# Score maxima of two attention layers: one 128-row matmul per PSUM bank against two row-group matmuls into a bank pair, with new orders on all engines

## The chip, the cores and the metric

One core of a Trainium2 chip. The metric is device microseconds of one execution: 1703.42 us before the change (median of 3 runs, 1701.65 to 1704.16).

## What is computed

Two cross-attention layers over `x` (4 x 2048 x 512, float32) with 154 context rows per batch element. Layer 0 has 16 heads of 32, RMS norms and a residual; layer 1 has 8 heads of 16, a residual and a feed-forward part.

```python
# layer 0: query = x, context = ctx_1024
Q, K, V = rmsnorm(query, g_q) @ Wq, rmsnorm(context, g_c) @ Wk, rmsnorm(context, g_c) @ Wv
attn = softmax(einsum("bhqd,bhkd->bhqk", Q, K) * scale)      # 16 heads
x = rmsnorm(query + (attn @ V) @ Wo, g_out)
# layer 1: Q = x, K = V = ctx_1024
attn = softmax(einsum("bqhd,bkhd->bhqk", Q @ W_q, K @ W_k) * scale)   # 8 heads
X = Q + (attn @ (V @ W_v)) @ W_o
out = relu(X @ w1.T + b1) @ w2.T + b2 + X
```

## The kernel before

**Tiles and stages.** The 8192 query rows are cut into 16 tiles of 512. Each tile goes through three stages: `f` (norm, query projection, score maxima of layer 0), `a` (scores, exponentials, values, output projection and norm of layer 0) and `b` (all of layer 1). One turn of the loop runs `f` of tile i+2, `a` of tile i+1 and `b` of tile i together; all five engines follow orders that are written out by hand in their `step` functions, and wait for each other by semaphores that count named steps (`PE_F`, `DVE_B` and so on). A preamble of some 150 us makes keys, values and masks of the four batch elements and writes them to HBM as two images, which are loaded again when the batch element changes (`load_image0`, `load_image1`, `load_blocks0`).

**The maxima.** The softmax needs each row's largest score per head. A maximum unit (`max_unit`, L1341; in layer 1 `max_unit1`, L1427) multiplies 128 query rows by a block-diagonal key matrix: 128 rows of the array, 308 columns, which are the scores of two heads. VectorE then takes the two maxima (`maxima` L966, `maxima1` L1031). A tile has 32 such units in `f` and 16 in `b`. Each stage has two PSUM banks, which all its steps take in turn (`RING_F`, `RING_A`, `RING_B`), so that TensorE can fill one bank while VectorE reads the other. At the end the maxima are transposed (`max_transpose` L1348), negated on ScalarE (`neg_max`) and sent to row 96 of the stacked queries (`stack_max0`).

**The end of a turn.** TensorE ends a turn with `ffn_out` (L1243, weights W2) in four parts f0 to f3, four transposes of the normed rows (`x2_transpose` L1410) and the max transpose, with maximum units between them; the next turn begins with `query1`, which waits for the last `x2_lo` (L1017) of VectorE. VectorE's `residual_out` (L1081) turns f0 to f3 into `outb`, which has two buffers: f2 may only be written when the store of f0 has landed, f3 when that of f1 has. ScalarE's `x2_evac` (L677, L678) begins once f3 has been read.

**SyncE** issues all DMAs in one order: `keep_x` (copy of the input tile, L453), `load_x`, `load_xt`, the 12 transfers of `stack0` (L431, queries re-laid for the scores), three output stores (L444), `stack_max0` (L440), the fourth store. `stack0` waits for both halves of the split query (`qh3` of ScalarE, `ql3` of VectorE) before its first transfer.

Of the kernel before, what the change touches and what calls it, by code (L numbers as in the profile page):

```python
# [80 lines left out]
def order_qm():  # L81

    return ["q0", "q1"] + [n for m in range(2, G0) for n in nums("m{}", 8 * m - 8)[8 * m - 16:] + [f"q{m}"]] \
        + nums("m{}", 32)[16:]


def order_scores():
# [3 lines left out]
    for g in range(G0 - 1):  # L91
# [16 lines left out]
              + ["ql0", "ql1"] + nums("mx{}", 8) + ["ql2"] + nums("mx{}", 16)[8:] + ["ql3"] + nums("mx{}", 32)[16:])  # L108
# [10 lines left out]
PE_B = Steps(["q"] + nums("m{}", 16) + ["mt"]  # L119
# [4 lines left out]
DVE_B = Steps(["ql"] + nums("mx{}", 16) + ["od0", "rc0", "on0", "od1", "rc1", "on1", "ot", "ol"]  # L124
# [5 lines left out]
def in_turn(units, banks):  # L130
    return [(u, banks[i % len(banks)]) for i, u in enumerate(units)]
# [3 lines left out]
RING_F = in_turn(PE_F.names, (0, 1))  # L135
READER_F = {"xb": ("dve", f"xn{C - 1}"), **{f"q{m}": ("dve", f"ql{m}") for m in range(G0)},
            **{f"m{n}": ("dve", f"mx{n}") for n in range(32)}, "mt": ("act", "negm")}
RING_A = in_turn([n for n in PE_A.names if n[0] not in "wv"], (0, 1))
# [3 lines left out]
RING_B = in_turn(["q"] + nums("m{}", 16) + ["mt"] + [n for g in range(G1) for n in [f"r{g}"] + nums(f"s{g}" + "{}", 4)] \  # L142
    + nums("xo{}", C) + nums("h{}", C) + nums("f{}", C), (0, 1))
READER_B = {"q": ("dve", "ql"), **{f"m{n}": ("dve", f"mx{n}") for n in range(16)}, "mt": ("act", "negm"),
# [7 lines left out]
def bank_before(ring, unit):  # L152

    same = [u for u, bank in ring if bank == dict(ring)[unit]]
    k = same.index(unit)
    return (same[k - 1], 0) if k else (same[-1], 1)


def bank_f(unit):
    return dict(RING_F)[unit]  # L160


def bank_a(unit):
    return dict(RING_A)[unit]


def bank_b(unit):
    return dict(RING_B)[unit]

# [20 lines left out]
def build(nc, x, xt, ctxt, mask, mask_col, wq, wk, wv, wo, gq, gc, gout, wq1, wk1, wv1, wo1, w1t, b1, w2t, b2, out):  # L190
    stack = ExitStack()
    with stack:
# [87 lines left out]
        psum = [stack.enter_context(nc.psum_tensor(f"bank{i}", [P, T], F32)) for i in range(8)]  # L280
# [32 lines left out]
        def stack_keys(copy, j):  # L313
# [3 lines left out]
            return copy(Kblk[32 * j:32 * j + 32, :, j * SK:(j + 1) * SK], KTs[32 * j:32 * j + 32, 0, :, 0:SK])  # L317
# [12 lines left out]
        def _(sp):  # L330
# [57 lines left out]

            def load_image1(b_):
                if not static_first(b_):  # L390
# [3 lines left out]
            def load_blocks0(f):  # L394

                if not static_first(f):
                    sp.wait_ge(pe_f, PE_F.upto(f - 1, "m31"))
# [3 lines left out]
            def load_image0(a):  # L401

                if not static_first(a):
# [4 lines left out]
            def stack1(b_):  # L408

                lo, hi = value(DVE_B.upto(b_, "ql")), value(ACT_B.upto(b_, "qh"))  # L410
                if not static_first(b_):
                    used = value(PE_B.upto(b_ - 1, "r1"))
                    sp.wait_ge(pe_b, used)
                sp.wait_ge(dve_b, lo)
                sp.wait_ge(act_b, hi)
                for piece, part in enumerate((0, 0, 1)):
                    for j in range(4):
                        sp.dma_start(Q1st[32 * piece:32 * piece + 32, j, :],
                                     Q1s[32 * j:32 * j + 32, part, :]).then_inc(stack1_in, 16)

            def stack0(f):

                hi, lo = value(ACT_F.upto(f, "qh3")), value(DVE_F.upto(f, "ql3"))
                if not static_first(f):
# [1356 lines left out]
```

## Time and profile before

| what | value |
|---|---|
| median of 3 runs | 1703.42 us (1701.65 to 1704.16) |
| profiled execution, its own time | 1703.38 us |
| its span (first to last instruction) | 1701.7 us, so 1.7 us lie around it |
| PE busy | 1467.8 us, 86% |
| DVE busy | 1113.6 us, 65% |
| ACT busy | 678.9 us, 40% |
| POOL busy | 305.2 us, 18% |
| mean granted TensorE clock | 0.914 |

PE is TensorE's matmuls, DVE VectorE, ACT ScalarE, POOL GpSimd, SP SyncE. A busy share is an average over the preamble, the steady turns and both ends. Matmuls overlap in the records (the next starts before the one ahead has ended), so what one costs on TensorE is the distance from its start to the next one's start.

### The profile page before, as it was taken

The page shows a single profiled execution, that of the slowest core. Times are in us where ns is not written, and L with a number is a line of the kernel's source. Part 1 is how long each engine was busy: PE and PEld are TensorE (multiplying, and loading weights), DVE is VectorE, ACT ScalarE, POOL GpSimd, SP SyncE. Part 2 cuts the span into 40 slices and gives each one's busy share as a digit, 9 for nine tenths or more (in the row PEclk, how much of TensorE's full clock was granted, in tenths as well). Part 3 has the DMA queues.
Part 4 walks back from the last instruction along what each step waited for, and adds up shares of the span by engine and source line. Part 5 has one row for each costly group of instructions (what it writes and reads, how often), then busy time and mean ns, then how long its engine had stood idle before and what let it go on. Part 6 is the DMA issues. An engine that isn't in the chain of part 4 may idle for free.

```text
span 1701.7 us, 26793 instructions
## 1 busy us (share of the span) xinstructions
PE 1467.8 (86%) x8208; PEld 613.6 (36%) x8208; DVE 1113.6 (65%) x2284; ACT 678.9 (40%) x1325; POOL 305.2 (18%) x292
## 2 busy tenths in 40 slices
PE   3454598989898999989898989899998989898978
PEld 2342132433334242434343333434342434333322
DVE  8885564857576676758585756667665857675644
ACT  2213335444343526253534434352625444443422
POOL 0001021212121212212121112121211212121201
PEclk9666697989898999999898989999998999999988
DMA  5315204140505041312305050404141130403010
GB/s 195 130 69 200 63 23 121 41 106 1 140 20 148 23 130 37 101 44 82 78 31 140 0 162 5 136 9 129 31 113 57 66 101 25 121 0 96 2 35 25
DMA packets 77564, 129.16 MB, mean 76 GB/s; under 512 B 11764, under 2 KB 44404, under 8 KB 74460
## 3 DMA queue, kind: packets, MB, share of 16 engines
q1 hardware_dynamic: 77532, 128.76, 25.7%
q8 instruction: 17, 0.28, 0.1%
q14 instruction: 15, 0.12, 0.0%
HBM read 52.91 MB, written 27.18 MB: 47 GB/s over the span
## 4 chain that ended last, share of the span: by engine, by line
PE 56%; issue 11%; DMA 11%; DVE 9%; SPq 7%; ACT 3%; POOL 1%; DVEq 0%; ACTq 0%; POOLq 0%
PE bank L1243 26%; SPq L431 6%; DMA out<-outb 5%; PE bank L1365 4%; PE bank L1377 4%; PE bank L1381 4%; PE bank L1393 4%; DMA xres<-xin 3%; DVE mx L966 3%; PE bank L1427 2%; DMA img<-image 2%; PE bank L1341 2%; PE bank L1464 2%; PE bank L1410 2%; PE bank L1444 2%
## 5 line engine op out<-in xcount | busy, mean ns | idle before, releaser
L966 DVE TENSOR_REDUCE mx<-bank 128x2 f32<-128x308 f32 x512 | 231.1, 472 | 61.9 <-PE bank L1341 57.1
L1243 PE MATMUL bank<-WO,AO 128*128 128x512 f16 x768 | 197.2, 379 | 3.2 <-POOL AO L554 3.1
L1243 PE MATMUL bank<-AT,WQ 128*128 128x512 f16 x768 | 187.4, 386 | 2.9 <-POOL AT L550 2.8
L1341 PE MATMUL bank<-img,Qs 128*128 128x308 f16 x512 | 146.7, 306 | 45.2 <-DVE mx L966 38.2
L1031 DVE TENSOR_REDUCE mx<-bank 128x2 f32<-128x308 f32 x256 | 112.0, 474 | 106.1 <-PE bank L1427 104.9
L1243 PE MATMUL bank<-XS,W 128*128 128x512 f16 x768 | 179.0, 380 | 0.6 <-DVE XS L1068 0.6
L1243 PE MATMUL bank<-HS,W 128*128 128x512 f16 x768 | 177.0, 379 | 0.1
L651 ACT ACTIVATE Pr<-bank 128x512 f32<-128x512 f32 x256 | 141.9, 594 | 83.8 <-PE bank L1365 82.7
L558 POOL TENSOR_TENSOR ry<-msy,mhalf 128x1 f32<-128x1 f32 x64 | 63.3, 988 | 617.9 <-DVE msy L1007 617.9
L677 ACT ACTIVATE XT<-bank 128x512 f32<-128x512 f32 x64 | 38.2, 597 | 235.2 <-DVE outb L1081 200.3
L698 ACT ACTIVATE Pr<-bank 128x512 f32<-128x512 f32 x160 | 88.6, 595 | 101.0 <-PE bank L1449 69.3
L554 POOL TENSOR_TENSOR AO<-ybuf,AO 128x512 f16<-128x512 f32 x64 | 81.9, 1300 | 192.3 <-ACT AO L665 192.3
L1081 DVE SCALAR_TENSOR_TENSOR outb<-bank,XT 128x512 f32<-128x512 f32 x64 | 44.1, 689 | 107.1 <-DMA out<-outb 55.9
L1243 PEld LDWEIGHTS bank<-AT,WQ 128*128 128x128 f16 x768 | 74.5, 99 | 102.1 <-issue 17.2
L550 POOL TENSOR_TENSOR AT<-xt_in,AT 128x512 f16<-128x512 f32 x64 | 73.0, 1164 | 197.8 <-ACT AT L632 197.8
L638 ACT ACTIVATE Qs<-bank 128x512 f16<-128x512 f32 x64 | 38.1, 595 | 175.3 <-PE bank L1243 175.3
L1243 PEld LDWEIGHTS bank<-WO,AO 128*128 128x128 f16 x768 | 73.2, 98 | 95.2 <-issue 17.6
L1243 PEld LDWEIGHTS bank<-XS,W 128*128 128x128 f16 x768 | 75.1, 98 | 86.1 <-DVE XS L1068 1.4
L1243 PEld LDWEIGHTS bank<-HS,W 128*128 128x128 f16 x768 | 75.0, 98 | 82.9 <-DVE HS L1074 3.7
L1365 PE MATMUL bank<-Qst,img 97*128 97x512 f16 x256 | 96.5, 411 | 1.4 <-ACT Pr L659 0.2
L1341 PEld LDWEIGHTS bank<-img,Qs 128*128 128x128 f16 x512 | 51.0, 100 | 115.9 <-DVE mx L966 58.5
L974 DVE COPY ybuf<-bank 128x512 f32<-128x512 f32 x64 | 44.1, 689 | 66.8 <-PE bank L1381 66.8
(185 smaller groups left out, 2252.1 us busy)
## 6 DMA issues: line engine op xcount, KB each, us to landing
Qst<-Qs SPq DMA_DIRECT2D x192, 128.0 KB, 7.8
xin<-x SPq DMA_DIRECT2D x16, 1024.0 KB, 5.2
xt_in<-xt SPq DMA_DIRECT2D x16, 1024.0 KB, 8.3
xres<-xin SPq DMA_DIRECT2D x16, 1024.0 KB, 4.6
out<-outb SPq DMA_DIRECT2D x64, 256.0 KB, 2.1
image<-img SPq DMA_DIRECT2D x4, 1656.0 KB, 5.4
Q1st<-Q1s SPq DMA_DIRECT2D x192, 32.0 KB, 1.8
img<-image SPq DMA_DIRECT2D x4, 1040.0 KB, 5.5
```

The costliest lines, as they stand in the source:

```text
L431: sp.dma_start(Qst[32 * piece:32 * piece + 32, j::4, :], Qs[32 * j:32 * j + 32, part, :, :]).then_inc(stack0_in, 16)
L550: pool.tensor_tensor(AT[:, 1, c, :], xt_in[:, c, :], AT[:, 0, c, :], ALU.subtract).then_inc(pool_f, 1)
L554: pool.tensor_tensor(AO[:, 1, m, :], Ou[:, m, :], AO[:, 0, m, :], ALU.subtract).then_inc(pool_a, 1)
L651: act.activation(Pr[:, 4 * (g % 2) + j, :], ring_a[bank_a(f"s{g}{j}")][:, :], ACT.Exp).then_inc(act_a, 1)
L698: act.activation(Pr[:, slot, :], ring_b[bank_b(unit)][:, :], ACT.Exp).then_inc(act_b, 1)
L966: dve.tensor_reduce(mx[:, s, 4 * m + 2 * half:4 * m + 2 * half + 2], ring_f[bank_f(f"m{n}")][:, 0:UNIT].rearrange("p (h k) -> p h k", h=2) ...
L1031: dve.tensor_reduce(mx1[:, s, j::4], ring_b[bank_b(f"m{n}")][:, 0:UNIT].rearrange("p (h k) -> p h k", h=2), AX.X, ALU.max).then_inc(dve_b, 1)
L1243: ins = pe.matmul(dst, lhs(p, c), rhs(q, c), start=c == 0 and n == 0, stop=c == chunks - 1 and n == len(PASSES) - 1)
L1341: pe.matmul(bank[:, 0:UNIT], Qs[:, 0, m, s * P:(s + 1) * P], Kblk[:, m, half * UNIT:(half + 1) * UNIT], start=True, stop=True).then_inc(pe ...
L1365: pe.matmul(bank[:, :], Kst[0:97, 4 * g + j, 0:KM], Qst[0:97, 4 * g + j, :], start=True, stop=True).then_inc(pe_a, 1)
L1377: pe.matmul(bank_o[32 * j:32 * j + 32, :], V0[:, h * D0:(h + 1) * D0], Pr[:, 4 * (g % 2) + j, :], start=True, stop=False)
L1381: ins = pe.matmul(bank_o[32 * q:32 * q + 32, :], V0r[rows, q * D0:(q + 1) * D0], Pr[rows, 8 + q, :], start=False, stop=True)
```

## The change

A maximum unit becomes two matmuls that use different rows of the array: in layer 0 rows 0 to 63 and 64 to 127, in layer 1 two neighbouring groups of 32 rows. Each has 308 columns and writes its own bank of the stage's pair; one VectorE instruction takes the four maxima from both banks. There are half as many units (16 and 8 a tile), and a unit now takes both banks of its stage. The key blocks lose their zero halves, so that the images in HBM shrink, and layer 1's blocks are made by one copy instead of eight multiplications. The orders of all five engines are written anew; on SyncE `stack0` and `stack1` are issued in pieces, each with its own wait.

```diff
-K0_ST, K0_BLK, K0_V, K0_VR, K0_E, K0_ER = H0 * KA, G0 * 4 * SK, 2 * D, 2 * 4 * D0, 2 * 4 * 32, 2 * 32
+K0_ST, K0_BLK, K0_V, K0_VR, K0_E, K0_ER = H0 * KA, G0 * UNIT, 2 * D, 2 * 4 * D0, 2 * 4 * 32, 2 * 32
-K1_ST, K1_BLK, K1_V, K1_VR = H1 * KA, H1 * SK, 2 * H1 * 32, 2 * G1 * P
+K1_ST, K1_BLK, K1_V, K1_VR = H1 * KA, UNIT, 2 * H1 * 32, 2 * G1 * P
...
+def in_turn(units):
+
+    taken, i = [], 0
+    for u in units:
+        taken.append((u, (0, 1) if is_max(u) else (i % 2,)))
+        i += 0 if is_max(u) else 1
+    return taken
...
-            def stack0(f):
-
-                hi, lo = value(ACT_F.upto(f, "qh3")), value(DVE_F.upto(f, "ql3"))
...
+            def stack0(f, piece):
+
+                part = (0, 0, 1)[piece]
+                split = value(DVE_F.upto(f, "ql3") if part else ACT_F.upto(f, "qh3"))
...
+                sp.wait_ge(dve_f if part else act_f, split)
+                for j in range(4):
+                    sp.dma_start(Qst[32 * piece:32 * piece + 32, j::4, :],
+                                 Qs[32 * j:32 * j + 32, part, :, :]).then_inc(stack0_in, 16)
...
-                        for h in range(H1):
-                            ins = dve.tensor_scalar(K1blk[:, h * SK:(h + 1) * SK], KTs1[:, 0, 0, 0:SK], sel[:, h:h + 1],
-                                                    None, ALU.mult)
-                        ins.then_inc(pre_dve, 1)
+                        dve.tensor_copy(K1blk.rearrange("p (a k) -> p a k", a=2), KTs1[:, 0, 1:3, 0:SK]).then_inc(pre_dve, 1)
...
-                dve.tensor_reduce(mx[:, s, 4 * m + 2 * half:4 * m + 2 * half + 2],
-                                  ring_f[bank_f(f"m{n}")][:, 0:UNIT].rearrange("p (h k) -> p h k", h=2),
+                dve.tensor_reduce(mx[:, s, 4 * m:4 * m + 4].rearrange("p (b h) -> p b h", b=2),
+                                  pairs[0][:, :, 0:UNIT].rearrange("p b (h k) -> p b h k", h=2),
                                   AX.X, ALU.max).then_inc(dve_f, 1)
...
-                pe.matmul(bank[:, 0:UNIT], Qs[:, 0, m, s * P:(s + 1) * P], Kblk[:, m, half * UNIT:(half + 1) * UNIT],
-                          start=True, stop=True).then_inc(pe_f, 1)
+                for half in range(2):
+                    rows = slice(64 * half, 64 * half + 64)
+                    ins = pe.matmul(ring_f[half][:, 0:UNIT], Qs[rows, 0, m, s * P:(s + 1) * P], Kblk[rows, m, :],
+                                    start=True, stop=True)
+                ins.then_inc(pe_f, 1)
...
-                pe.matmul(bank[:, 0:UNIT], Q1s[:, 0, s * P:(s + 1) * P], K1blk[:, j * UNIT:(j + 1) * UNIT],
-                          start=True, stop=True).then_inc(pe_b, 1)
+                for half in range(2):
+                    rows = slice(64 * two + 32 * half, 64 * two + 32 * half + 32)
+                    ins = pe.matmul(ring_b[half][:, 0:UNIT], Q1s[rows, 0, s * P:(s + 1) * P], K1blk[rows, :],
+                                    start=True, stop=True)
+                ins.then_inc(pe_b, 1)
```

TensorE in the second half of a turn, where the hidden layer of `b` (XS with W1) runs and the maximum units of `f` (img0 with Qs) stand between its pieces. Before:

```order
L1243 MATMUL bank4<-XS,W1 128x512 x6
L1243 MATMUL bank0<-AT,WQ 128x512 x3
L1341 MATMUL bank1<-img0,Qs 128x308
L1243 MATMUL bank5<-XS,W1 128x512 x9
L1341 MATMUL bank0<-img0,Qs 128x308
L1243 MATMUL bank5<-XS,W1 128x512 x3
L1341 MATMUL bank1<-img0,Qs 128x308
L1243 MATMUL bank4<-XS,W1 128x512 x3
L1341 MATMUL bank0<-img0,Qs 128x308
```

And with the change (`pair0` holds the two banks of `f`, `pair2` those of `b`):

```order
L1268 MATMUL pair2<-XS,W1 128x512 x12
L1368 MATMUL pair0<-img0,Qs 128x308 x2
L1268 MATMUL pair2<-XS,W1 128x512 x6
L1368 MATMUL pair0<-img0,Qs 128x308 x2
L1268 MATMUL pair2<-XS,W1 128x512 x9
L1368 MATMUL pair0<-img0,Qs 128x308 x2
L1268 MATMUL pair2<-XS,W1 128x512 x6
L1368 MATMUL pair0<-img0,Qs 128x308 x2
```

A unit is now two short matmuls with 128-row matmuls on both sides, and 6 to 9 of those stand between one unit and the next.

VectorE at the end of a turn, from f2 on (L1081, in the changed kernel L1119, is `residual_out`; L966, then L1003, the maxima; L1017, then L1054, `x2_lo`). Before:

```order
L1081 SCALAR_TENSOR_TENSOR outb<-bank4,XT 128x512
L966 TENSOR_REDUCE mx<-bank1 128x2
L1081 SCALAR_TENSOR_TENSOR outb<-bank5,XT 128x512
L966 TENSOR_REDUCE mx<-bank0 128x2
L966 TENSOR_REDUCE mx<-bank1 128x2
L966 TENSOR_REDUCE mx<-bank0 128x2
L1017 TENSOR_TENSOR XS<-bank2,XS 128x4x128
```

And with the change:

```order
L1003 TENSOR_REDUCE mx<-pair0 128x4
L1119 SCALAR_TENSOR_TENSOR outb<-pair2,XT 128x512 x2
L1003 TENSOR_REDUCE mx<-pair0 128x4
L1119 SCALAR_TENSOR_TENSOR outb<-pair2,XT 128x512 x2
L1003 TENSOR_REDUCE mx<-pair0 128x4
L1054 TENSOR_TENSOR XS<-pair1,XS 128x4x128
L1044 TENSOR_SCALAR msy<-ssy 128x1
```

Six maxima stood behind f2 (the four shown and two after the second `x2_lo`); one is left, behind f3.

SyncE from `keep_x` to the end of a turn. Before:

```order
L453 DMA xres<-xin 128x2048
L460 DMA xin<-x 128x4x512
L467 DMA xt_in<-xt 128x4x512
L431 DMA Qst<-Qs 32x4x512 x12
L444 DMA out<-outb 128x512 x3
L440 DMA Qst<-negs 1x16x512
L444 DMA out<-outb 128x512
```

And with the change:

```order
L473 DMA xres<-xin 128x2048
L485 DMA xin<-x 128x4x512
L497 DMA xt_in<-xt 128x4x512
L451 DMA Qst<-Qs 32x4x512 x4
L464 DMA out<-outb 128x512 x2
L451 DMA Qst<-Qs 32x4x512 x8
L464 DMA out<-outb 128x512 x2
L460 DMA Qst<-negs 1x16x512
```

The first two stores stand behind four of the twelve `stack0` transfers instead of behind all twelve; the last eight transfers now stand behind the second store.

## Rows read from the trace of the kernel before

**Rows 1.** Windows by turn; columns: span, busy (instructions) of engines, clock, DMA share, GB/s.

```profile
733.60:822.80 89.20, 83.78 (x466) 34.51 (x465) 61.11 (x117) 39.46 (x79) 18.56 (x17) 0.98 0.24 69
...
914.40:1010.00 95.60, 86.78 (x465) 35.32 (x464) 61.25 (x118) 39.68 (x79) 18.55 (x17) 0.93 0.27 76
...
sum 1108.60, PE 1030.34 PEld 419.13 DVE 733.30 ACT 474.23 POOL 222.65; mean PE 85.86 PEld 34.93 DVE 61.11 ACT 39.52 POOL 18.55
```

**Rows 2.** PE's waits, 362 to 1470 us (12 turns): us, times, longest.

```profile
PE bank L1341 <- DVE mx L966: 31.5, 24, 2.8
PE bank L1410 <- DVE ybuf L1011: 14.6, 15, 1.3
...
PE bank L1359 <- DMA img<-image: 7.1, 3, 3.6
PE bank L1427 <- DMA img<-image: 4.2, 3, 1.5
```

**Rows 3.** DVE's waits in the same 12 turns.

```profile
DVE outb L1081 <- DMA out<-outb: 51.0, 12, 5.1
```

**Rows 4.** PE timeline, end of a turn: start, duration, [idle before <-releaser].

```profile
725.34 0.60 PE L1410 MATMUL bank<-ident,ybuf 128*128 128x128 f32 x4
728.15 0.30 PE L1341 MATMUL bank<-img,Qs 128*128 128x308 f16 x1 [2.21 <-DVE mx L966]
...
735.67 2.77 PE L1243 MATMUL bank<-XS,WQ 128*128 128x512 f16 x12 [1.05 <-DVE XS L1017]
```

**Rows 5.** DVE timeline, end of the same turn.

```profile
727.02 0.69 DVE L1081 SCALAR_TENSOR_TENSOR outb<-bank,XT 128x512 f32<-128x512 f32 x1 [4.50 <-DMA out<-outb]
...
728.01 0.68 DVE L1081 SCALAR_TENSOR_TENSOR outb<-bank,XT 128x512 f32<-128x512 f32 x1
```

**Rows 6.** SP's queue in the same turn: start, duration of the issues.

```profile
710.92 9.75 SPq L431 DMA_DIRECT2D Qst<-Qs  x12
720.85 7.37 SPq L444 DMA_DIRECT2D out<-outb  x3
```

**Rows 7.** PE timeline, a dense stretch with two maximum units.

```profile
705.64 0.29 PE L1341 MATMUL bank<-img,Qs 128*128 128x308 f16 x1
705.77 2.11 PE L1243 MATMUL bank<-XS,W 128*128 128x512 f16 x9
707.71 0.29 PE L1341 MATMUL bank<-img,Qs 128*128 128x308 f16 x1
```

**Rows 8.** PE timeline, matmuls on different parts of the array (rows*columns used).

```profile
743.72 0.38 PE L1365 MATMUL bank<-Qst,img 97*128 97x512 f16 x1
744.03 1.06 PE L1377 MATMUL bank<-Pr,img 128*32 128x512 f32 x8
745.03 1.06 PE L1381 MATMUL bank<-Pr,img 32*32 32x512 f32 x8
...
746.69 1.06 PE L1390 MATMUL bank<-Pr,img 128*32 128x512 f32 x8
747.57 1.04 PE L1393 MATMUL bank<-Pr,img 128*32 128x512 f32 x8
748.55 0.43 PE L1427 MATMUL bank<-img,Q1s 128*128 128x308 f16 x2
```

**Rows 9.** Groups by line and form: count, busy us, mean ns, idle before.

```profile
L966 DVE TENSOR_REDUCE mx<-bank 128x2 f32<-128x308 f32 x512 | 231.1, 472 | 61.9 <-PE bank L1341 57.1
...
L875 DVE TENSOR_REDUCE csum<-OD 128x4 f32<-128x640 f32 x8 | 6.6, 820 | 0.3
```

**Rows 10.** Timelines of PE and DVE, one maximum unit and its reduction.

```profile
774.54 0.29 PE L1341 MATMUL bank<-img,Qs 128*128 128x308 f16 x1
...
774.87 0.48 DVE L966 TENSOR_REDUCE mx<-bank 128x2 f32<-128x308 f32 x1 [0.30 <-PE bank L1341]
```

**Rows 11.** DVE timeline, the preamble and the first turn.

```profile
109.32 1.45 DVE L931 TENSOR_SCALAR img<-Qs,sel 128x154 f16<-128x154 f16 x8
...
184.44 7.52 DVE L966 TENSOR_REDUCE mx<-bank 128x2 f32<-128x308 f32 x16
```

More of the change, by code:

```diff
@@ L152, in bank_before @@
 def bank_before(ring, unit):
-    same = [u for u, bank in ring if bank == dict(ring)[unit]]
-    k = same.index(unit)
-    return (same[k - 1], 0) if k else (same[-1], 1)
+    before = set()
+    for bank in dict(ring)[unit]:
+        same = [u for u, banks in ring if bank in banks]
+        k = same.index(unit)
+        before.add((same[k - 1], 0) if k else (same[-1], 1))
+    return sorted(before)
 def bank_f(unit):
-    return dict(RING_F)[unit]
+    return dict(RING_F)[unit][0]
 def bank_a(unit):
-    return dict(RING_A)[unit]
+    return dict(RING_A)[unit][0]
 def bank_b(unit):
-    return dict(RING_B)[unit]
+    return dict(RING_B)[unit][0]
 def static_first(t):
@@ L279, in build @@
         KTs, KTs1 = Qs[:, :, :, 0:KA], Qs[:, :, :, KA:2 * KA]
-        psum = [stack.enter_context(nc.psum_tensor(f"bank{i}", [P, T], F32)) for i in range(8)]
+        pairs = [stack.enter_context(nc.psum_tensor(f"pair{i}", [P, 2, T], F32)) for i in range(4)]
+        psum = [pair[:, i, :] for pair in pairs for i in range(2)]
         ring_f, ring_a, ring_b, bank_o, bank_d = psum[0:2], psum[2:4], psum[4:6], psum[6], psum[7]
@@ L747, in step @@
                     exps1(b_, 0, 4)
-                    for n in range(4):
+                    for n in range(3):
                         exps1(b_, 0, n)
@@ L752, in step @@
                 if a is not None:
-                    for n in range(3):
+                    o_hi(a, 0)
+                if b_ is not None:
+                    exps1(b_, 0, 3)
+                if a is not None:
+                    for n in range(1, 3):
                         o_hi(a, n)
@@ L790, in step @@
                     neg_max(f)
+                if a is not None:
+                    for n in range(2, 4):
+                        x2_evac(a, n)
             step(0, None, None)
@@ L1089, in step @@
                 if b_ is not None:
-                    for n in range(8):
+                    q1_lo(b_)
+                    for n in range(3):
                         maxima1(b_, n)
@@ L1105, in step @@
                 if b_ is not None:
-                    for n in range(11, 16):
+                    for n in range(6, 8):
                         maxima1(b_, n)
@@ L1146, in step @@
                 if f is not None:
-                    for n in range(8, 11):
+                    maxima(f, 4)
+                if a is not None:
+                    residual_y(a, 1)
+                    mean_y(a, 0)
+                if f is not None:
+                    for n in range(5, 7):
                         maxima(f, n)
+                if a is not None:
+                    residual_y(a, 2)
+                    mean_y(a, 1)
                 if b_ is not None:
@@ L1152, in step @@
                 if f is not None:
-                    for n in range(11, 13):
-                        maxima(f, n)
+                    maxima(f, 7)
                 if b_ is not None:
@@ L1217, in step @@
                     norm_y(a, 3)
-                if f is not None:
-                    for n in range(30, 32):
-                        maxima(f, n)
-                if a is not None:
                     for n in range(2, 4):
@@ L1646, in step @@
                 if a is not None:
-                    project_out(a, 3, 0)
+                    for n in range(2):
+                        project_out(a, 3, n)
                 if f is not None:
-                    for n in range(11, 13):
-                        max_unit(f, n)
+                    max_unit(f, 7)
                 if b_ is not None:
```

513 lines of the change are left out of this document (230 added, 283 removed).

## The prediction

> **What bounds the kernel now.** The windows by turn come first [rows 1]: a steady turn takes 92.4 us (1108.6 over 12) and TensorE is busy for 85.86 of them, VectorE for 61.11. So a turn is mostly TensorE's own work, and some 6.5 us in which it waits. The waits say where [rows 2]: a maximum unit waits for VectorE's maxima for 31.5 us in 24 cases, two a turn, and the x2 transposes wait 14.6 us. Both lie at the end of the turn. One such end [rows 4]: the last `ffn_out` matmul is followed at 725.34 by the x2 transposes; TensorE then stands for 2.21 us, and `query1` of the next turn starts only at 735.67, 10.3 us later. The cause is on VectorE [rows 5]: `residual_out` of f2 stood 4.50 us for a store to land, f3 followed at 728.01, and the maxima for which TensorE waits are queued behind them. It happens in every turn (51.0 us in 12 cases [rows 3]). On SyncE the store that is waited for was issued at 720.85, after twelve `stack0` issues of 9.75 us [rows 6], and landed at 727.0. So two things can move the time: what a unit costs on TensorE in the dense part, and when the stores go out.
>
> **Part 1: two matmuls instead of two units, on TensorE.** In the dense stretch a unit moves its follower by 0.13 us, and a 512-column matmul by 0.216 (nine in 1.94) [rows 7]. Two units cost 0.26. With the change the two halves cost 0.13 if both row groups run at once, 0.26 if one after the other. No row shows two row groups at once. The nearest are the column groups: eight 32-column matmuls follow each other in 0.88 us (746.69 to 747.57 [rows 8]), 0.11 each, less than the 0.216 of a single fp16 one of that length, so different parts of the array do work together. I take 0.13. That removes 24 x 0.13 = 3.1 us a turn.
>
> The Trainium skill (TensorEngine Tiling (Array Packing), Key Properties) says that tiles are independent and can load weights and multiply in parallel; no run here shows it for rows. By it the sum is as taken; without it, it is the first rival's.
>
> **Part 2: changes of form.** Where matmuls of one form follow another (128\*32, L1390 to L1393) the distance is 0.88 us; where only the rows change (L1377 to L1381, 128\*32 to 32\*32) it is 1.00; from 128\*32 to full width (L1393 to L1427) 0.98; from full width to 128\*32 (L1365 to L1377) 0.31 instead of 0.22 [rows 8]. A change of form costs 0.09 to 0.12 us of TensorE, also when only rows change. The 64-row form with all columns has no row, so its bounds are 0 and 0.12; I take 0.10, since the nearest row (rows alone change) is at the upper end. How many: a unit between two full matmuls adds two changes; one that has a narrow neighbour anyway adds one or none. By the new order `f` gets 31 (m3 stands beside the narrow `values1` and adds one) and `b` 11 (its unit 0 stands between narrow `scores_rest` and adds none, units 4, 5 and 7 one each). 42 x 0.10 = 4.2 us a turn. Parts 1 and 2 together make the dense part 1.1 us longer.
>
> The Trainium skill, same page and section, states that changing the tiling mode drains TensorE, which speaks against this change. The distances above agree for forms of 32 columns; if it didn't hold for rows, the sum would be the second rival's.
>
> **Part 3: VectorE.** A reduction of 308 columns takes 472 ns, one of 640 columns (from SBUF) 820 [rows 9], so 1.05 ns a column; 616 columns then take 0.47 + 0.32 = 0.80 us (bounds: 0.47, and twice that, 0.94). Two old ones were 0.94, so VectorE saves 24 x 0.15 = 3.6 us a turn. That is worth nothing by itself: it is busy for 61 of 92 us. But the stage's two banks are now both taken by a unit, so TensorE can't fill one while the other is read. From a unit's start to its reduction 0.33 us pass [rows 10], then 0.80: 1.13 us before the next unit may start. The new order puts 6 to 9 full matmuls between units (1.3 to 1.9 us), and 1.08 at the tightest place (three of `project_out`, two scores), so I take no wait; if VectorE is late with something else, this cover is gone (third rival). In the first turn there is no other work: sixteen units ran at VectorE's pace, 7.52 us, 0.47 each [rows 11], 0.94 for two. Now two take 1.13 and a change of form, some 1.25: 16 x 0.31 = 5 us more, and the last turn with 8 units 2.5 more. Together +8.
>
> **Part 4: the end of the turn.** The first store stands behind four transfers instead of twelve, 3.3 us of issues instead of 9.75 [rows 6], so SyncE is free at 714.2 and the store goes out when f0 is ready, some 2.8 us earlier. Even with the old 6.1 us to landing it is there by 724.1, before f3's matmuls are done (725.34). Then f3's residual starts 0.25 us after its matmuls instead of 2.67 (728.01 - 725.34 [rows 4, 5]). What follows from there to `query1` (7.0 us: ScalarE's copies, `x2_lo`, the last norms and transposes) I take as it is. The gain here is 2.4 us in this turn; I take 2.1. The other eight transfers now go out behind the second store, at 0.81 us each until about 727.4; they are wanted after `query1`, at 738.4, and the last two stores behind them are waited for only in the next turn. So nothing new is late. Next late is the x2 chain itself: `query1` still waits for `x2_lo`.
>
> **Part 5: the rest.** In the preamble eight multiplications of 1.45 us become one copy (as one of them, 0.18), four times on VectorE's chain [rows 11]: -5 us. Image 1 shrinks by a quarter (1768 to 1306 columns), of 4.2 us of waits for it [rows 2]: -1. Image 0 without blocks keeps its size. POOL's and ScalarE's new orders I cost at nothing: POOL is busy for 18.55 and ScalarE for 39.52 of 92 us [rows 1].
>
> **Sum.** A steady turn: +1.1 - 2.1 = -1.0 us, thirteen times -13. With -5, -1 and +8 that is -11. The profiled execution took 1703.38 us (span 1701.7 and 1.7 around it), the median of the runs is 1703.42, so the forecast is 1692 us, 0.65% faster. Three runs of this kernel can't tell less than 0.2%, 3.4 us, from no change.
>
> **Rivals.**
> - *The row groups run one after the other.* Then part 1 removes nothing: 3.1 us more in each of 15.5 turns, 1740 us, slower. The change would halve the work on paper only. It decides from a pair of 0.17 us on (1.0 us over 24 pairs). For it: no row shows the overlap. Against it: the column groups.
> - *Row groups need no change of form.* Part 2 falls away, 4.2 us x 15 turns: 1629 us. For it: the 64-row form has all columns, and the rows shown all change to or from 32. Against it: 128\*32 to 32\*32 pays in full.
> - *Single buffering.* VectorE comes late to a unit, and TensorE waits for both banks. 0.1 us for each of 24 units is 2.4 us a turn, 31 in all: 1723 us. From 0.05 us a unit the gain is gone. For it: 1.08 against 1.13 us at the tightest place, and other VectorE work of 0.7 us between maxima. Against: VectorE is idle for 31 us of a turn.
> - *The clock.* Turns differ with the granted clock: 89.2 us at 0.98, 95.6 at 0.93 [rows 1]. If the shorter wait at the end keeps it up, another 1.5 us a turn go: 1672 us. For it: VectorE and ScalarE did the same work in both turns. Against: `query1` still waits some 7 us after f3.
>
> **Chances.** Forecast 0.55 (its own range 1680 to 1704), one after the other 0.12, no change of form 0.08, single buffering 0.15, clock 0.10. The range leaves out the first two rivals: 1650 to 1730. Faster by over 0.2%: most of the forecast (0.45), no change of form and the clock, 0.63. Within 0.2%: 0.09. Slower: the row groups, most of single buffering, a little of the forecast, 0.28.
>
> **What would show it.** The distance from a pair to its follower: 0.32 to 0.35 us between full matmuls if parts 1 and 2 hold (0.46 without overlap, 0.14 without a change of form). The waits: `outb` for its store should be gone from VectorE, and TensorE's wait for the maxima at the turn's end with it; f3 should follow its matmuls within 0.3 us. Reductions of 616 columns at about 0.80 us. Waits of pairs for maxima in the dense part would show single buffering. The forecast is wrong above all if the overlap or the price of a change of form is another, because 24 pairs and 42 changes stand in each turn.

## The result, and the profile after

The changed kernel takes 1741.15 us (median of 4 runs, 1740.05 to 1741.57), the one before, measured beside it, 1703.77: a ratio of 1.0221, 95% interval [1.0203, 1.0239]. It is 2.2% slower; 1692 us were forecast. The profiled execution has a span of 1739.1 us (before 1701.7) and a mean granted clock of 0.892 (before 0.914).

The windows by turn, two neighbouring ones and the sum over the twelve steady turns (columns as in [rows 1]; the clock stands ahead of the DMA share):

```profile
737.90:834.90 97.00, 91.65 (x465) 31.82 (x466) 58.56 (x93) 39.72 (x79) 18.50 (x17) 0.89 0.22 64
834.90:925.60 90.70, 85.20 (x464) 31.05 (x464) 58.52 (x93) 39.51 (x79) 18.49 (x17) 0.96 0.24 72
...
sum 1126.60, PE 1061.35 PEld 377.48 DVE 702.43 ACT 475.41 POOL 221.96; mean PE 88.45 PEld 31.46 DVE 58.54 ACT 39.62 POOL 18.50
```

Two kinds of turn alternate: 97.0 us at a clock of 0.89, 90.7 at 0.96. Together they are 1.5 us a turn longer than [rows 1]. VectorE has less to do (58.54 for 61.11 us), so it is not what grew. TensorE's busy time grew by 2.6 us a turn, with as many matmuls in it (x464 to x466).

PE's waits in these turns, against [rows 2]; the last row is VectorE's, against [rows 3]:

```profile
PE pair L1268 <- DVE XS L1054: 22.8, 12, 1.9
PE pair L1438 <- DVE ybuf L1048: 22.2, 24, 1.2
...
PE pair L1376 <- DVE mx L1003: 5.7, 12, 0.5
PE pair L1457 <- DVE mx L1068: 4.1, 18, 0.2
```

```profile
DVE outb L1119 <- PE pair L1268: 69.1, 48, 2.2
```

The wait of `residual_out` for a store (51.0 us) is gone: `outb` now waits for TensorE alone. So is TensorE's wait for the maxima at the end of a turn (31.5 us; 5.7 are left at the transpose). The same place in TensorE's timeline, against [rows 4]:

```profile
736.76 0.66 PE L1438 MATMUL pair<-ident,ybuf 128*128 128x128 f32 x4
737.89 0.60 PE L1376 MATMUL pair<-ident,mx 128*16 128x128 f32 x4 [0.48 <-DVE mx L1003]
739.74 0.66 PE L1438 MATMUL pair<-ident,ybuf 128*128 128x128 f32 x4 [1.25 <-DVE ybuf L1048]
741.00 0.66 PE L1438 MATMUL pair<-ident,ybuf 128*128 128x128 f32 x4 [0.60 <-DVE ybuf L1048]
743.55 5.21 PE L1268 MATMUL pair<-XS,WQ 128*128 128x512 f16 x12 [1.90 <-DVE XS L1054]
```

What waits are left stand together, with little work between them, and `query1` behind them takes 5.21 us for what took 2.77 in [rows 4], which is a turn at full clock; the means over the twelve turns, below, are nearly the same before and after. And the dense stretch, against [rows 7]:

```profile
818.11 0.30 PE L1368 MATMUL pair<-img,Qs 64*128 64x308 f16 x2
818.35 1.47 PE L1268 MATMUL pair<-XS,W 128*128 128x512 f16 x6
819.75 0.31 PE L1368 MATMUL pair<-img,Qs 64*128 64x308 f16 x2
```

Two matmuls on different row groups are done in 0.30 us, where one over all rows took 0.29: they run at once. The pair moves its follower by 0.24 us, and the six full matmuls ahead of it take 1.40 from their start to its start (818.35 to 819.75), 0.10 more than six times 0.216. So a pair costs 0.34, inside the 0.32 to 0.35 that the forecast named.

Where the time is, by stretch: means over the twelve turns, from the first start of one kind of matmul to that of the next in TensorE's timeline.

| stretch | before | after | forecast of the difference |
|---|---|---|---|
| x2 transposes to `query1` (end of turn) | 10.1 | 7.8 | -2.1 |
| `query1` to `scores_rest` | 4.6 | 4.7 | 0 |
| `scores_rest` to first `values` | 6.5 | 6.7 | 0 |
| first `values` to query 0 | 17.1 | 19.3 | 0 |
| query 0 to x2 transposes (dense part) | 54.1 | 55.4 | +1.1 |
| turn | 92.4 | 93.9 | -1.0 |

The two terms that were forecast came. The loss stands in a stretch that was costed at nothing. It is 17.06 us in the short turns, and 21.5 in the long ones. The second and third stretch hide a loss too: in the kernel before, 11.3 us of waits for the images lay in them [rows 2], 0.9 us a turn, and none of these waits is left (SyncE now loads image 0 ahead of image 1). Without them both stretches grew by some 0.6 us. TensorE from the scores on, in the long turn and 95 us later in the short one:

```profile
750.02 0.40 PE L1387 MATMUL pair<-Qst,img 97*32 97x512 f16 x4 [0.71 <-ACT Pr L699]
750.58 0.30 PE L1457 MATMUL pair<-img,Q1s 32*128 32x308 f16 x2 [0.16 <-issue]
...
751.78 0.31 PE L1457 MATMUL pair<-img,Q1s 32*128 32x308 f16 x2 [0.24 <-DVE mx L1068]
...
755.17 0.43 PE L1457 MATMUL pair<-img,Q1s 32*128 32x308 f16 x2
755.54 0.61 PE L1393 MATMUL pair<-Qst,img 97*128 97x512 f16 x1
756.08 1.94 PE L1405 MATMUL pair<-Pr,img 128*32 128x512 f32 x8
757.94 1.93 PE L1409 MATMUL pair<-Pr,img 32*32 32x512 f32 x8
...
765.90 1.06 PE L1405 MATMUL pair<-Pr,img 128*32 128x512 f32 x8
...
850.72 0.30 PE L1457 MATMUL pair<-img,Q1s 32*128 32x308 f16 x2
850.95 0.39 PE L1393 MATMUL pair<-Qst,img 97*128 97x512 f16 x1
851.27 1.06 PE L1405 MATMUL pair<-Pr,img 128*32 128x512 f32 x8
```

From 752 on no row has an idle time: TensorE waits for nothing, and yet eight `values` matmuls take 1.94 us instead of 1.06. That is the lower level of its clock, 1.2 instead of 2.4 GHz, from 751.9 to 765.6 in this turn, and in every second one. The fall itself comes right behind three short waits (0.71, 0.16 and 0.24 us); what is strange is that the clock then stays down for 13.7 us of work without a gap. In the kernel before it falls among the scores too, in six of the twelve turns, but is back after 3.4 to 6.8 us, ahead of the first `values`, and the stretch takes 17.08 us in every turn. What is new here are layer 1's units on 32 rows (L1457). They aren't enough by themselves: the short turns have the same units behind the same waits, and the clock stays up.

Outside the steady turns, the first one, against [rows 11] (VectorE's timeline):

```profile
174.04 0.80 DVE L1003 TENSOR_REDUCE mx<-pair 128x4 f32<-128x616 f32 x1 [0.45 <-PE pair L1368]
175.25 0.80 DVE L1003 TENSOR_REDUCE mx<-pair 128x4 f32<-128x616 f32 x1 [0.40 <-PE pair L1368]
176.58 0.80 DVE L1003 TENSOR_REDUCE mx<-pair 128x4 f32<-128x616 f32 x1 [0.54 <-PE pair L1368]
```

A reduction of both banks takes 0.80 us, as forecast, but VectorE now waits 0.40 to 0.54 us for each pair, since the next can only start when both banks are read: 1.2 to 1.33 us a pair, for 0.94 for two units before. The preamble is 5.9 us shorter (first norm of the input at 145.1 instead of 151.0), yet the first max transpose comes at 195.2 instead of 192.1.

### The profile page after: what moved, and what is told of

It is laid out like the page before. It is cut to its first block, busy times and chain, and to the rows that moved or that the text cites. A ratio compares the mean times of both kernels' runs of the same rounds, so it can differ in the third digit from the quotient of the medians.

```text
span 1739.1 us, 25810 instructions
## 1 busy us (share of the span) xinstructions
PE 1505.3 (87%) x8208; PEld 562.2 (32%) x8208; DVE 1068.1 (61%) x1872; ACT 680.8 (39%) x1325; POOL 301.3 (17%) x292
## 4 chain that ended last, share of the span: by engine, by line
PE 78%; issue 9%; DVE 8%; ACT 3%; POOL 1%; DMA 1%; ACTq 0%; DVEq 0%; POOLq 0%
PE pair L1268 46%; PE pair L1393 5%; PE pair L1405 4%; PE pair L1409 4%; PE pair L1421 4%; PE pair L1368 4%; PE pair L1457 2%; PE pair L1475 2%; PE pair L1495 2%; PE pair L1490 2%; PE pair L1418 1%; DVE mx L1068 1%; DVE XS L1054 1%; DVE mx L1003 1%; ACT XS L718 1%
## 5 line engine op out<-in xcount | busy, mean ns | idle before, releaser
L1003 DVE TENSOR_REDUCE mx<-pair 128x4 f32<-128x616 f32 x256 | 204.3, 798 | 98.5 <-PE pair L1368 98.5
L691 ACT ACTIVATE Pr<-pair 128x512 f32<-128x512 f32 x256 | 142.8, 596 | 147.9 <-PE pair L1393 145.9
L1268 PE MATMUL pair<-AT,WQ 128*128 128x512 f16 x768 | 186.7, 389 | 4.6 <-POOL AT L585 2.8
L1268 PE MATMUL pair<-WO,AO 128*128 128x512 f16 x768 | 187.0, 380 | 0.8 <-POOL AO L589 0.8
L1268 PE MATMUL pair<-XS,W 128*128 128x512 f16 x768 | 181.0, 380 | 0.4 <-DVE XS L1106 0.4
L1268 PE MATMUL pair<-HS,W 128*128 128x512 f16 x768 | 173.6, 379 | 0.1
L1068 DVE TENSOR_REDUCE mx<-pair 128x4 f32<-128x616 f32 x128 | 102.3, 799 | 110.0 <-PE pair L1457 110.0
L738 ACT ACTIVATE Pr<-pair 128x512 f32<-128x512 f32 x160 | 88.8, 596 | 104.4 <-PE pair L1480 75.8
L1268 PEld LDWEIGHTS pair<-AT,WQ 128*128 128x128 f16 x768 | 75.0, 100 | 107.8 <-issue 19.5
L1393 PE MATMUL pair<-Qst,img 97*128 97x512 f16 x256 | 103.4, 456 | 1.1 <-ACT Pr L699 0.6
L1368 PE MATMUL pair<-img,Qs 64*128 64x308 f16 x512 | 80.3, 310 | 26.8 <-DVE mx L1003 18.0
L1268 PE MATMUL pair<-XS,WQ 128*128 128x512 f16 x192 | 75.8, 577 | 30.6 <-DVE XS L1054 30.6
L1119 DVE SCALAR_TENSOR_TENSOR outb<-pair,XT 128x512 f32<-128x512 f32 x64 | 44.3, 692 | 93.8 <-PE pair L1268 93.8
L1268 PEld LDWEIGHTS pair<-WO,AO 128*128 128x128 f16 x768 | 69.7, 98 | 96.3 <-issue 12.6
```

Of the source, the lines that this page charges most:

```text
L691: act.activation(Pr[:, 4 * (g % 2) + j, :], ring_a[bank_a(f"s{g}{j}")][:, :], ACT.Exp).then_inc(act_a, 1)
L738: act.activation(Pr[:, slot, :], ring_b[bank_b(unit)][:, :], ACT.Exp).then_inc(act_b, 1)
L1003: dve.tensor_reduce(mx[:, s, 4 * m:4 * m + 4].rearrange("p (b h) -> p b h", b=2), pairs[0][:, :, 0:UNIT].rearrange("p b (h k) -> p b h k", ...
L1068: dve.tensor_reduce(mx1[:, s, :].rearrange("p (h j) -> p j h", h=2)[:, 2 * two:2 * two + 2, :], pairs[2][:, :, 0:UNIT].rearrange("p b (h k ...
L1268: ins = pe.matmul(dst, lhs(p, c), rhs(q, c), start=c == 0 and n == 0, stop=c == chunks - 1 and n == len(PASSES) - 1)
L1368: ins = pe.matmul(ring_f[half][:, 0:UNIT], Qs[rows, 0, m, s * P:(s + 1) * P], Kblk[rows, m, :], start=True, stop=True)
```

## The experiments

The theories: **H1**, layer 1's units on 32 rows have the clock at its lower level in the scores and values stretch; **H2**, the new orders, with their concentrated wait at the end of the turn, do it whatever the units are; **H3**, layer 0's 64-row units. Below, "a turn" is the mean of the same twelve turns. The ratios are to the kernel before as measured beside each run: 1703.1 us for the first four, 1703.76 for the next four, 1702.29 for the last three.

**1. Layer 1 over all rows.** The changed kernel, but

```diff
-                    rows = slice(64 * two + 32 * half, 64 * two + 32 * half + 32)
-                    ins = pe.matmul(ring_b[half][:, 0:UNIT], Q1s[rows, 0, s * P:(s + 1) * P], K1blk[rows, :],
-                                    start=True, stop=True)
+                    j = 2 * two + half
+                    ins = pe.matmul(ring_b[half][:, 0:UNIT], Q1s[:, 0, s * P:(s + 1) * P],
+                                    K1blk[:, j * UNIT:(j + 1) * UNIT], start=True, stop=True)
```

and the eight multiplications in the preamble for the zero-padded block.

> The changed kernel, but layer 1's unit is two matmuls over all 128 rows into the bank pair (key block with zero halves again, eight multiplications in the preamble); orders and the VectorE instruction stay. On prices alone: no change of form for 11 places (-1.1 us a turn), two 128-row matmuls instead of a pair (+0.13 x 8 = +1.0), preamble +5: about 1746 us. Theory H1 (the 32-row units in the scores stretch are what takes the granted clock down there): the half-clock stretch of 13.7 us in every second turn goes, 3 us a turn, about 1708 us, clock back at 0.91. Theory H2 (the new orders at the turn's end do it, whatever the form): the stretch stays, 1746 us.

Measured: 1714.23 us (ratio 1.0058 [1.0038, 1.0079]), 27 us less than the changed kernel, although the preamble is longer again (first max transpose at 200.1). A turn takes 91.7 us. The groups by line over the steady turns, here and in the changed kernel (the last number ahead of the idle time is the mean of one):

```profile
L1408 PE MATMUL pair<-Pr,img 128*32 128x512 f32 x384 | 51.1, 605 | 0.0
```

```profile
L1405 PE MATMUL pair<-Pr,img 128*32 128x512 f32 x384 | 56.4, 662 | 0.0
```

The mean of a `values` matmul is back at 605 ns, and the stretch at 17.08 us in every turn. The same place of a turn as above, with the same three waits, now of units over all rows:

```profile
835.38 0.40 PE L1390 MATMUL pair<-Qst,img 97*32 97x512 f16 x4 [0.71 <-ACT Pr L699]
835.94 0.44 PE L1460 MATMUL pair<-img,Q1s 128*128 128x308 f16 x2 [0.16 <-issue]
...
837.27 0.60 PE L1460 MATMUL pair<-img,Q1s 128*128 128x308 f16 x2 [0.24 <-DVE mx L1071]
...
841.47 1.07 PE L1408 MATMUL pair<-Pr,img 128*32 128x512 f32 x8
```

The clock falls here as well, at 837.4 (and so in three of the twelve turns), but it is back 3.4 us later, where it took 13.7 in the changed kernel. So H1 holds for this stretch, in this form: the clock falls behind these waits without the narrow units too, and what they do is keep it from coming back.

**2. Both layers over all rows.** Layer 0's units change in the same way, with the wide key block:

```diff
-                    ins = pe.matmul(ring_f[half][:, 0:UNIT], Qs[rows, 0, m, s * P:(s + 1) * P], Kblk[rows, m, :],
-                                    start=True, stop=True)
+                    ins = pe.matmul(ring_f[half][:, 0:UNIT], Qs[:, 0, m, s * P:(s + 1) * P],
+                                    Kblk[:, m, half * UNIT:(half + 1) * UNIT], start=True, stop=True)
```

> The changed kernel with all units over 128 rows in both layers: pairs, one VectorE instruction for both banks and all new orders stay, only the row groups go. On prices: 42 changes of form fall away (-4.2 us a turn), 24 second matmuls come back (+3.1): -1.1 us a turn, -17, and +5 in the preamble: 1729 us if the clock stays as in the changed kernel (H2: the orders set it). If the row groups set the clock (H1 or H3, layer 1's or layer 0's), another 3 us a turn come back: about 1690 us, clock 0.91 or more.

Measured: 1700.97 us (0.9992 [0.9978, 1.0007]), 90.4 us a turn. So the row groups cost 40 us together; this version, with pairs and all new orders, is as fast as the kernel before. `query1` still runs at the lower clock for part of every turn (4.3 to 5.2 us): that part is not the row groups'.

**3. Layer 0 alone over all rows**, with only layer 0's part of run 2.

> The changed kernel with layer 0's units over all 128 rows; layer 1 keeps its row groups. On prices: 31 changes of form fall away (-3.1 us a turn), 16 second matmuls come back (+2.1): -1.0 us a turn, about 1726 us with the clock as it is. H3 (layer 0's 64-row units in the dense stretch take the clock down later): the half-clock stretches shrink and it comes to about 1690 us. H1 and H2: 1726 us, alternating turns stay.

Measured: 1721.67 us (1.0118 [1.0091, 1.0145]). The dense part takes 54.3 instead of 55.4 us: 1.1 us a turn, the price of the 64-row units at full clock, as forecast. The long turns stay (94.8 to 96.3 us, `values` stretch 20.2 to 21.8): H3 falls.

**4. The kernel before, with the early stores alone.**

```diff
-                    stack0(f)
+                    stack0(f, 0)
                 if b_ is not None:
-                    for n in range(3):
+                    for n in range(2):
                         store(b_, n)
                 if f is not None:
+                    for n in range(1, 3):
+                        stack0(f, n)
+                if b_ is not None:
+                    for n in range(2, 4):
+                        store(b_, n)
+                if f is not None:
                     stack_max0(f)
-                if b_ is not None:
-                    store(b_, 3)
```

with `stack0` cut into three pieces as in the change.

> The kernel before with one part of the change alone: SyncE issues the queries' re-layout in three pieces and the first two stores behind the first piece. If the gain at the turn's end is worth what the trace of the changed kernel shows there (2.1 us a turn), about 1676 us. H2 in its sharpest form (the shorter, differently placed wait at the turn's end is what brings the clock down later): nothing gained or a loss, 1704 us or more, with a lower granted clock than 0.914.

Measured: 1659.24 us (0.9746 [0.9722, 0.9771]), 2.5% faster than before. The windows over its twelve turns (the clock is the 0.98):

```profile
356.50:1420.40 1063.90, 1008.04 (x5568) 410.36 (x5569) 733.41 (x1405) 474.03 (x936) 222.58 (x204) 0.98 0.26 77
```

88.7 us a turn, 3.7 less than [rows 1]. The end of the turn gives 2.4 (10.1 to 7.7 us); `query1` 0.7 and the stretch to `values` 0.6. Of these 1.3, some 0.45 are shorter waits for the images (5.9 us in the twelve turns, against 11.3 in [rows 2]):

```profile
PE bank L1362 <- DMA img<-image: 3.8, 3, 1.5
PE bank L1430 <- DMA img<-image: 2.1, 3, 0.8
```

The rest comes because both run less often at the lower clock. This is the forecast's clock rival, in the part of the change to which it belongs. H2 in its sharp form falls.

**5. The kernel before, with layer 1's units on 32 rows**: one line, the same result, since the other rows hold zeros.

```diff
-                pe.matmul(bank[:, 0:UNIT], Q1s[:, 0, s * P:(s + 1) * P], K1blk[:, j * UNIT:(j + 1) * UNIT],
+                rows = slice(32 * j, 32 * j + 32)
+                pe.matmul(bank[:, 0:UNIT], Q1s[rows, 0, s * P:(s + 1) * P], K1blk[rows, j * UNIT:(j + 1) * UNIT],
```

> The kernel before with one edit: layer 1's unit multiplies only the 32 rows that hold its two heads (the others are zero); orders, banks, VectorE and SyncE stay. H1 (few rows in the scores stretch bring the granted clock down there): the stretch from the first values matmul to query 0 goes from 17.08 us to some 21 us in about half of the turns, as in the changed kernel, and the whole to 1725 us or more. If only the price of a change of form counts (up to two for each of 16 units, 0.10 each, and hidden where TensorE waits for ScalarE there): 17.1 us in all turns, 1703 to 1745 us by what is hidden.

Measured: 1753.56 us (1.0276 [1.0232, 1.032]). TensorE's timeline in one of its turns of 99 us:

```profile
1045.40 0.43 PE L1428 MATMUL bank<-img,Q1s 32*128 32x308 f16 x2
1045.76 0.61 PE L1365 MATMUL bank<-Qst,img 97*128 97x512 f16 x1
1046.30 1.94 PE L1377 MATMUL bank<-Pr,img 128*32 128x512 f32 x8
1048.17 1.93 PE L1381 MATMUL bank<-Pr,img 32*32 32x512 f32 x8
```

The same picture as in the changed kernel, without its pairs and orders. At full clock the `values` stretch takes 17.73 us in this kernel (0.65 for changes of form), in the slowed turns up to 22.2; the mean is 19.7. Ends of turns grew by 0.2 and `query1` by 0.5 as well.

**6. Run 2 with the end of the turn filled.** TensorE multiplies weights that nobody asked for, into a bank that is free there:

```diff
+            def filler(n):
+                for _ in range(n):
+                    pe.matmul(ring_f[0][:, :], WQ[:, 0, 0, 0:P], W1[:, 0, 0, :], start=True, stop=True)
...
+                    filler(6)
                     for n in range(4):
                         query1(b_, n)
...
                     max_transpose(f)
+                    if a is not None:
+                        filler(4)
                 if a is not None:
-                    for n in range(2, 4):
-                        x2_transpose(a, n)
+                    x2_transpose(a, 2)
+                if a is not None and f is not None:
+                    filler(2)
+                if a is not None:
+                    x2_transpose(a, 3)
```

> The version with full rows in both layers, and TensorE's waits at the end of a turn filled with matmuls that nobody reads (4, 2 and 6 of 512 columns, into a bank that is free there). In that version query1 runs at half clock in every turn (4.3 to 5.2 us to scores_rest, where 2.69 is full speed). If it is the concentrated wait ahead of it that brings the clock down, it takes 2.7 us, a turn 88.4 instead of 90.45 us, and the whole about 1675 us. If the clock falls for another reason, 1701 us, or up to 13 us more where the filling delays something.

Measured: 1665.9 us (0.9788 [0.9765, 0.981]), 35 us less than run 2. Its timeline at the end of a turn:

```profile
813.21 1.46 PE L1528 MATMUL pair<-W,WQ 128*128 128x512 f16 x6
815.26 2.76 PE L1270 MATMUL pair<-XS,WQ 128*128 128x512 f16 x12 [0.59 <-DVE XS L1056]
```

`query1` takes 2.76 us again, and a turn 88.2; the windows over the twelve turns show a clock of 1.00. So TensorE's waits ahead of `query1` bring the clock down for it. How much the new orders add by putting them side by side is not shown: with the old ones `query1` is slowed as well (4.6 us, of which 0.6 are waits for an image).

**7. The changed kernel, with work of full width beside layer 1's units**: behind each of the eight stands

```diff
+                    pe.matmul(ring_f[1][:, :], WQ[:, 0, 0, 0:P], W1[:, 0, 0, :], start=True, stop=True)
```

The first of the eight also waits until ScalarE has read that bank.

> The changed kernel with one full-width 512-column matmul that nobody reads behind each of layer 1's eight units. H1 in the form that little of the array at work lets the clock fall: the values stretch stays at 17.1 us in all turns, the alternation of 97.0 and 90.8 us goes, about 1705 us although 1.7 us of work a turn are added. If it is the form (or its changes) as such: the 13.7 us at half clock stay, 1741 to 1765 us.

Measured: 1713.81 us (1.0061 [1.0042, 1.008]), 27 us less than the changed kernel with 1.7 us of work a turn added. All twelve turns take 92.0 to 92.4 us: the alternation is gone. The groups by line over them:

```profile
L1405 PE MATMUL pair<-Pr,img 128*32 128x512 f32 x384 | 51.1, 605 | 0.0
```

The narrow units and their changes of form are all still there, so it is not the form as such: with full-width work beside them, the clock stays up among the scores and values. All twelve turns are alike, though, and in the changed kernel every second turn keeps its clock as well, so this run can't tell the work from a lucky moment; run 11, in which the clock does fall beside the same work, can.

**8. All new orders, with the old units**: two units over all rows in the place of a pair, each with its own bank and its own 308-column reduction.

```diff
+            def max_unit(f, n):
+                for k in (2 * n, 2 * n + 1):
+                    unit(f, k)
...
+            def maxima(f, n):
+                for k in (2 * n, 2 * n + 1):
+                    maximum(f, k)
```

`unit` and `maximum` are `max_unit` and `maxima` of before; layer 1 likewise.

> All new orders, but the units as before: each over 128 rows into one bank, with its own 308-column reduction, two in the place of a pair. If single buffering is what costs the first turn (14.6 us to the first max transpose, against the kernel before with early stores) and the last (10.5 us behind the last one) in the version with full rows and pairs: these 25 us go, about 1676 us, steady turns at 90.4 us as there. If the new orders cost them: 1701 us.

Measured: 1658.89 us (0.9743 [0.9722, 0.9763]), 42 us less than run 2 where 25 were expected. Its first turn on VectorE, and that of run 2:

```profile
184.07 7.52 DVE L1005 TENSOR_REDUCE mx<-pair 128x2 f32<-128x308 f32 x16
```

```profile
201.08 0.80 DVE L1005 TENSOR_REDUCE mx<-pair 128x4 f32<-128x616 f32 x1 [0.79 <-PE pair L1369]
```

0.47 us a unit without a wait, against 1.59 a pair with one of 0.79 (TensorE is at its lower clock there in run 2, and in run 8 for the second half of the 7.52 us). By the max transposes: 13.5 us to the first (191.7 for 205.2), 4.7 in the second turn, 6.7 behind the last, and 17.4 in the twelve steady turns (88.95 for 90.4 us). There the stretch from `scores_rest` to `values` is 5.67 instead of 6.47 us: run 2 waits for VectorE between its pairs,

```profile
926.01 0.44 PE L1458 MATMUL pair<-img,Q1s 128*128 128x308 f16 x2 [0.24 <-DVE mx L1070]
926.29 0.74 PE L1394 MATMUL pair<-Qst,img 97*128 97x512 f16 x2
927.35 0.44 PE L1458 MATMUL pair<-img,Q1s 128*128 128x308 f16 x2 [0.32 <-DVE mx L1070]
```

and `query1` follows with 0.5 us. So the bank pair itself, one instruction for two banks, is a loss of 42 us here, the clock that its waits cost included.

**9. Run 8 with the end of the turn filled** as in run 6.

> All new orders, the units as before (one bank and one reduction each), and the waits at the turn's end filled as in the version with full rows and pairs. Without the filling a steady turn takes 88.7 us, with query1 at 4.1 us to scores_rest; at full clock that is 2.7: 87.3 us a turn, 13 turns, about 1641 us. If the filling gains nothing where only 3.4 us of a turn are at half clock, 1659 us.

Measured: 1636.84 us (0.961 [0.9592, 0.9627]), 3.9% faster than the kernel before and the best version here.

```profile
356.40:1404.50 1048.10, 1017.29 (x5713) 417.22 (x5714) 721.11 (x1404) 472.79 (x937) 221.90 (x204) 1.00 0.26 78
```

The clock is 1.00 over these twelve turns, 87.3 us each.

**10. Run 9 with layer 0's units on 64 rows**, each half still with its own bank, wait and reduction.

```diff
-                pe.matmul(bank[:, 0:UNIT], Qs[:, 0, m, s * P:(s + 1) * P], Kblk[:, m, half * UNIT:(half + 1) * UNIT],
+                rows = slice(64 * half, 64 * half + 64)
+                pe.matmul(bank[:, 0:UNIT], Qs[rows, 0, m, s * P:(s + 1) * P], Kblk[rows, m, half * UNIT:(half + 1) * UNIT],
```

> As that version, but layer 0's units multiply only their 64 live rows, each half still into its own bank, with its own wait and its own reduction: row groups without the bank pair. The changed kernel's prices (31 changes of form at 0.10, 16 second matmuls saved at 0.13, measured there as +1.08 us a turn in the dense part) give +14 to +17 us, about 1656 us, with no clock lost. If the two halves don't overlap without the common start, +3.1 us a turn, about 1682 us. If row groups were free of the price (the loss of the changed kernel all clock), 1614 us.

Measured: 1658.07 us (0.9722 [0.9703, 0.9742]), 21 us more than run 9.

```profile
796.47 0.30 PE L1376 MATMUL pair<-img,Qs 64*128 64x308 f16 x2
796.70 2.76 PE L1277 MATMUL pair<-HS,W 128*128 128x512 f16 x12
```

The halves overlap without a common wait (0.30 us for two). A turn takes 88.4 instead of 87.3 us at the same clock: the price of the row groups alone is 1.1 us a turn, 15 over fourteen of them. The other 6 stand in the first two turns.

**11. The changed kernel with both fillings** (runs 6 and 7).

> The changed kernel, row groups and pairs included, with both fillings: behind layer 1's units and at the turn's end. Behind the units alone it came to 1714 us and 92.2 us a turn, with 6.8 us at half clock around query1. If the filling at the end holds the clock here as well, query1 takes 2.7 instead of 4.0 us and the transposes ahead of it 5.7 instead of 6.1: 90.4 us a turn, about 1690 us: the price of the change without its clock. If the pairs keep the clock down in another place, 1714 us.

Measured: 1694.75 us (0.9953 [0.9938, 0.9969]). Most turns take 90.4 us with the clock at full speed, as expected; three of the twelve are 1.2 to 3 us longer. In these the clock falls among the scores (at 376.1, 1011.0 and 1284.0) and is back after 6.8, 3.4 and 6.8 us. In the last of them:

```profile
1288.58 1.94 PE L1405 MATMUL pair<-Pr,img 128*32 128x512 f32 x8
...
1292.60 1.07 PE L1418 MATMUL pair<-Pr,img 128*32 128x512 f32 x8
```

So the fillers don't rule out the fall, but the clock comes back within 6.8 us of it, where it took 13.7 without them. Why it falls in these three turns and in no other is open.

## Why the prediction was wrong, point by point

**What came as forecast.** The row groups overlap (0.30 us for two). A change of form costs about 0.10 us. Together +1.1 us a turn was forecast and 1.1 measured (runs 1 to 3 and 10); the dense part grew by 1.3, of which 0.3 are the new orders (54.1 to 54.3 us with the old units in run 8). The reduction took 0.80 us. The store wait went, and the end of the turn became 2.4 us shorter (2.1 forecast). The preamble gave 5.9 us (5 forecast). The Trainium skill (TensorEngine Tiling (Array Packing), Key Properties) has both sides of this: tiles work independently, and changing the mode drains TensorE. The trace agrees with the first, at 0.30 us for two halves; of the second it shows the price alone, 0.34 us for the pair with its changes.

**The step that failed: that layer 1's units cost only their changes of form.** Part 2 counted eleven changes for `b`, and no step asked what narrow units do to the clock in a stretch whose other matmuls are narrow as well. The clock stood in the forecast as a rival that could only gain. Run 1 takes the row groups out of layer 1 and gets 27 us back, run 5 puts them alone into the kernel before and loses 50, run 7 keeps them, adds full-width work and gets 27 back. The clock falls behind short waits among the scores with and without these units; with them it stays down for 13.7 us in every second turn, without them for 3.4 (run 1). The steady turns should have become 1.0 us shorter and became 1.5 longer; the `values` stretch alone is 2.2 of these 2.5.

**Mis-sized: single buffering.** Part 3 took no wait in the steady turns and +8 us for the first and last. In run 2 against run 8 the bank pair costs 25 us in the first two turns and the last ones, and 1.45 a turn in between, 42 in all. The cover that was named, full matmuls between units, is there in the dense part, where no wait shows. But it was named for layer 0's units alone. It is missing where layer 1's units stand between single `scores` matmuls (waits of 0.24 and 0.32 us), and in a turn without other stages. In the changed kernel itself the first turn loses 9.0 us (its max transpose comes 3.1 later, though it starts 5.9 earlier), the second 5.7, and 9.5 come behind the last max transpose: 24 where 8 were forecast, part of it at the lower clock. (The third turn is 8.6 us shorter than before, and the one behind the twelve 9.7 longer; with 18 in the twelve turns and the shorter preamble that makes the 37.)

**Mis-sized: the early stores.** They were put at 2.1 us a turn, 27 in all. Alone they give 44 (run 4): 2.4 at the place itself, and 1.3 behind it, from a clock that is up more often and from shorter image waits. In the changed kernel this second part is lost, and not by the orders: with them and the old units (run 8) `query1` and the stretch to `values` take 4.2 and 5.7 us, with pairs (run 2) 4.8 and 6.5, in the changed kernel 4.7 and 6.7. Run 6 and run 9 fill the waits ahead of `query1` and get 35 and 22 us.

**Also mis-sized: the images.** Part 5 took 1 us, for image 1. The waits for them were 11.3 us in the twelve turns and are gone. Run 8 has this gain in full and run 4 half of it, and the two take the same time.

**The sum, read anew.** From 1703: all new orders with the old units 1659 (run 8), which the early stores alone reach as well (run 4); bank pairs 1701 (run 2); layer 0's row groups 1714 (run 1); layer 1's 1741. The change holds a gain of 45 us and three losses of 42, 13 and 27 (layer 1's after the 5 us that its key block saves in the preamble). The split between the layers depends on the order: by run 3, layer 1's alone cost 21, and layer 0's on top of them 19. The forecast had the sign of the first three. It took the first two for smaller than they are, the third for 15, and the last for a gain, since it saw the preamble there and nothing else.

**Not settled.** Why the long and short turns alternate so strictly, with the same units and waits in both. By what the narrow units keep the clock down. And whether more full rows in layer 1 than 32, but fewer than 128, would hold the clock, was not tried.

## What to carry to other kernels

Fewer rows for the same columns saved TensorE nothing here (a lone unit took 0.30 us on 32 rows in run 5, as on 128 before) unless two groups ran side by side, and then a pair between full-width matmuls pays for two changes of form, here more than the half unit saved. Before narrowing matmuls, look at what stands around them: where the neighbours are narrow too, read the granted clock of that stretch, and time the one-line version of the edit alone. When a change bundles orders, buffers and shapes, run each part by itself: the best version here kept the orders and none of the rest, with fillers that were no part of the change, and the gain of the orders is that of the early stores alone.

## What the runs showed of the hardware that was not expected

The granted clock, once it had fallen behind 1.1 us of short waits, stayed at its lower level for 13.7 us in which TensorE stood nowhere idle, where units of 32 rows stood between narrow matmuls (`values` matmuls of 605 ns on average became 662). With units over all rows it was back 3.4 us after the same waits (run 1), and with one full-width matmul behind each of the eight units within 6.8 us (run 11). And matmuls whose result nobody reads, in the waits ahead of `query1`, made a turn 2.2 us shorter (90.4 to 88.2), although TensorE had more to do.
